# Projections of K and V dealt out over the first iteration of a transformer layer

## What was changed

The projections ahead of iteration 0 are cut to Q of chunks 0 and 1 and K of chunk 0, with x(1) transposed behind Q of chunk 0. K of chunk 1 and V of both chunks become jobs between the steps of iteration 0, on TensorE and, for their copies, on ScalarE. The product with the values waits for the two halves of its own tile's V instead of a whole chunk's. The mask is loaded ahead of the value weights, and x(2) as soon as the value weights are in; VectorE expands W2 in step 3 of iteration 0, and GpSimd adds the bias of chunks 1 to 4 later.

```diff
--- before.py
+++ after.py
@@ -61,16 +61,17 @@
 
 def pool_jobs():
 
-    jobs = [("X1", 0, 0), ("X1", 0, 1), ("X1", 1, 0), ("X1", 1, 1)]
-    jobs += [(k, c, j) for k in ("Q", "K", "V") for c in range(2) for j in range(4)]
-    for n in range(NIDX):
+    jobs = [("X1", 0, 0), ("X1", 0, 1)] + [("Q", 0, j) for j in range(4)]
+    jobs += [("X1", 1, 0), ("X1", 1, 1)] + [("Q", 1, j) for j in range(4)] + [("K", 0, j) for j in range(4)]
+    jobs += [("K", 1, 0), ("K", 1, 1), ("V", 0, 0), ("V", 0, 1), ("K", 1, 2), ("K", 1, 3), ("V", 0, 2), ("V", 0, 3)]
+    jobs += [("V", 1, 0), ("V", 1, 1), ("V", 1, 2), ("BP", 0, 0), ("BP", 0, 1), ("V", 1, 3), ("PJ", 0, 0), ("PJ", 0, 1)]
+    for n in range(1, NIDX):
         a, b, z = n + 1, n - 1, n - 2
         order = [("Q", a, 0), ("WO", z, 0), ("WO", z, 1), ("Q", a, 1), ("Q", a, 2), ("WO", z, 2), ("Q", a, 3),
                  ("WO", z, 3), ("K", a, 0), ("PJ", b, 2), ("PJ", b, 3), ("K", a, 1), ("K", a, 2), ("K", a, 3),
-                 ("V", a, 0), ("BP", n, 0), ("BP", n, 1), ("V", a, 1), ("V", a, 2), ("WI", b, 0), ("PJ", n, 0),
+                 ("V", a, 0), ("V", a, 1), ("V", a, 2), ("WI", b, 0), ("PJ", n, 0),
                  ("PJ", n, 1), ("W2", b, 0), ("V", a, 3)]
-        jobs += [j for j in order if (j[1] == 0 if j[0] == "BP" else 0 <= j[1] < NIDX)
-                 and not (n == 0 and j[0] in "QKV")]
+        jobs += [j for j in order if 0 <= j[1] < NIDX]
     z = NIDX - 1
     jobs += [("WO", z - 1, j) for j in range(4)]
     jobs += [("WI", z, 0), ("PJ", z, 2), ("PJ", z, 3), ("W2", z, 0), ("WO", z, 0), ("WO", z, 1)]
@@ -252,11 +253,12 @@
             for i in range(TPC):
                 load_x(1, i)
             sp.wait_ge(m_wv, 16)
+            for i in range(TPC):
+                load_x(2, i)
             sp.dma_start(bpb[:, :], d_bproj.unsqueeze(0).broadcast_to([128, C])).then_inc(m_sm, 16)
             sp.wait_ge(m_wp, 16)
-            for c in (2, 3):
-                for i in range(TPC):
-                    load_x(c, i)
+            for i in range(TPC):
+                load_x(3, i)
 
             def x1_t(c, i):
 
@@ -327,9 +329,9 @@
             pool.dma_start(ident[:, :], d_ident).then_inc(m_id, 16)
             pool.dma_start(into(wqkv, 3 * C, 0, C), by_dc(d_wqkv, 0, C)).then_inc(m_wq, 16)
             pool.dma_start(into(wqkv, 3 * C, C, 2 * C), by_dc(d_wqkv, C, 2 * C)).then_inc(m_wk, 16)
-            pool.dma_start(into(wqkv, 3 * C, 2 * C, 3 * C), by_dc(d_wqkv, 2 * C, 3 * C)).then_inc(m_wv, 16)
             pool.dma_start(mask[:, :], d_mask).then_inc(m_mk, 16)
             pool.dma_start(eye[:, :], d_eye).then_inc(m_eye, 16)
+            pool.dma_start(into(wqkv, 3 * C, 2 * C, 3 * C), by_dc(d_wqkv, 2 * C, 3 * C)).then_inc(m_wv, 16)
             pool.dma_start(into(wproj, C, 0, C), by_dc(d_wproj, 0, C)).then_inc(m_wp, 16)
             pool.dma_start(into(win, 128, 0, 128), by_dc(d_win, 0, 128)).then_inc(m_wf, 16)
             pool.dma_start(wout[:, :], d_wout).then_inc(m_wu, 16)
@@ -363,15 +365,17 @@
                                         tmp[:, 2 * VA_W + w0:2 * VA_W + w0 + 4 * SLOT]).then_inc(m_fv)
 
             pool.wait_ge(m_bpd, 2)
-            for c in range(2):
-                for i in range(TPC):
-                    add_bias(c, i)
+            for i in range(TPC):
+                add_bias(0, i)
             for n in range(NIDX):
                 far_values(TPC * n)
+                if n in (1, 2):
+                    for i in range(TPC):
+                        add_bias(2 * n - 1, i)
                 far_values(TPC * n + 1)
-                if n + 2 < NIDX:
+                if n and n + 2 < NIDX:
                     for i in range(TPC):
-                        add_bias(n + 2, i)
+                        add_bias(2 * n if n < 3 else n + 2, i)
 
 
         @block.vector
@@ -490,11 +494,6 @@
             dve.tensor_copy(view(xT2, 0, (128, NDC), (1, 128)), view(col, BV, (1, NDC), (0, 128))).then_inc(m_bvt)
             pad_q(0)
             pad_q(1)
-            dve.wait_ge(m_eye, 16)
-            for ic in range(8):
-                w2 = dve.tensor_scalar(w2exp[:, ic * 128:(ic + 1) * 128], eye[:, :], col[:, W2C + ic:W2C + ic + 1],
-                                       None, OP.mult)
-            w2.then_inc(m_w2x)
             dve.wait_ge(m_mk, 16)
 
             for n in range(NIDX):
@@ -511,6 +510,12 @@
                             pad_q(TPC * n + 1)
                         if prev:
                             ln2_norm(TPC * (n - 1))
+                    if s == 3 and n == 0:
+                        dve.wait_ge(m_eye, 16)
+                        for ic in range(8):
+                            w2 = dve.tensor_scalar(w2exp[:, ic * 128:(ic + 1) * 128], eye[:, :],
+                                                   col[:, W2C + ic:W2C + ic + 1], None, OP.mult)
+                        w2.then_inc(m_w2x)
                     if s == 1 and prev2:
                         resid2(n - 2, 0)
                         resid2(n - 2, 1)
@@ -671,23 +676,29 @@
             for i in range(TPC):
                 x1_copy(0, i)
             ln1_rstd(1)
+            for j in range(4):
+                q_copy(0, j)
             for i in range(TPC):
                 x1_copy(1, i)
-            for c in range(2):
-                for j in range(4):
-                    q_copy(c, j)
-            for c in range(2):
-                for j in range(4):
-                    k_copy(c, j)
+            for j in range(4):
+                q_copy(1, j)
+            for j in range(4):
+                k_copy(0, j)
             act.wait_ge(m_const, 3)
-            for c in range(2):
-                for j in range(4):
-                    v_copy(c, j)
 
             for n in range(NIDX):
                 nxt, ahead, prev = n + 1 < NIDX, n + 2 < NIDX, n >= 1
                 for s in range(16):
                     exp_p(16 * n + s)
+                    if n == 0 and s in (0, 1, 3, 4):
+                        k_copy(1, (0, 1, 3, 4).index(s))
+                    if n == 0 and s == 2:
+                        v_copy(0, 0)
+                        v_copy(0, 1)
+                    if n == 0 and s in (5, 6):
+                        v_copy(0, s - 3)
+                    if n == 0 and s in (7, 8):
+                        v_copy(1, s - 7)
                     if s in (0, 1, 2, 3) and nxt and n:
                         q_copy(n + 1, s)
                     if s == 7 and prev:
@@ -697,15 +708,15 @@
                     if s == 10:
                         if ahead:
                             ln1_rstd(n + 2)
-                        if nxt and n:
-                            v_copy(n + 1, 0)
+                        if nxt:
+                            v_copy(n + 1, 0 if n else 2)
                     if s == 11 and nxt:
                         far_exp(TPC * (n + 1))
                         if n:
                             v_copy(n + 1, 1)
                     if s == 12:
-                        if nxt and n:
-                            v_copy(n + 1, 2)
+                        if nxt:
+                            v_copy(n + 1, 2 if n else 3)
                         if prev:
                             s_copy(n - 1)
                     if s == 14 and nxt:
@@ -834,7 +845,7 @@
                 nd = min(2, qg_of(t) + 1)
                 pe.wait_ge(m_mask, s + 1)
                 if hp == 0:
-                    pe.wait_ge(m_ve, 4 * (t // TPC) + 4)
+                    pe.wait_ge(m_ve, 2 * t + 2)
                     if t:
                         pe.wait_ge(m_on, t)
                 if hp == 6 and t % TPC and t + TPC < NTL and FART[t + TPC + 1]:
@@ -924,21 +935,18 @@
                           stop=True).then_inc(m_wo)
 
             pe.wait_ge(m_id, 16)
-            for c in range(2):
-                for i in range(TPC):
-                    x1(c, i)
+            for i in range(TPC):
+                x1(0, i)
             pe.wait_ge(m_wq, 16)
-            for c in range(2):
-                for j in range(4):
-                    q(c, j)
+            for j in range(4):
+                q(0, j)
+            for i in range(TPC):
+                x1(1, i)
+            for j in range(4):
+                q(1, j)
             pe.wait_ge(m_wk, 16)
-            for c in range(2):
-                for j in range(4):
-                    k(c, j)
-            pe.wait_ge(m_wv, 16)
-            for c in range(2):
-                for j in range(4):
-                    v(c, j)
+            for j in range(4):
+                k(0, j)
             pe.wait_ge(m_const, 3)
 
             for n in range(NIDX):
@@ -964,6 +972,16 @@
                             q(n + 1, s)
                         if prev2:
                             w_out(n - 2, s)
+                    if n == 0 and s in (0, 1, 3, 4):
+                        k(1, (0, 1, 3, 4).index(s))
+                    if n == 0 and s == 2:
+                        pe.wait_ge(m_wv, 16)
+                        v(0, 0)
```

(13 more changed lines are left out.)

## What the kernel has to compute

```python
# attention, 16 heads of 64
h = layernorm(x)
q, k, v = split(h @ W_qkv + b_qkv)
attn = where(fenwick_mask, q @ k.T * 64 ** -0.5, -inf)
x = x + softmax(attn) @ v @ W_proj + b_proj
# feed-forward
s = layernorm(x) @ Win + bin_
hid = relu(s[..., None] * W1 + b1)
g = einsum('btmh,mh->btm', hid, W2) + b2
x = x + g @ Wout + bout
```

## Baseline

| engine | busy us | share of the span |
|---|---|---|
| TensorE, matmuls | 639.0 | 88% |
| TensorE, weight loads | 448.1 | 62% |
| VectorE | 513.1 | 71% |
| ScalarE | 378.2 | 52% |
| GpSimd | 340.7 | 47% |

### Its profile

How to read it: one execution, slowest core, us unless ns; L and a number is a source line. 1 busy time by engine, 2 the same in 40 slices (tenths; PEclk the granted TensorE clock), 3 DMA queues, 4 the chain that set the end, 5 groups by cost and what they waited for, 6 DMA issues and landing times.

```text
span 722.2 us, 17673 instructions; the slowest of 8 cores (719.9 to 722.2 us)
## 1 busy us (share of the span) xinstructions
PE 639.0 (88%) x5598; PEld 448.1 (62%) x5660; DVE 513.1 (71%) x868; ACT 378.2 (52%) x873; POOL 340.7 (47%) x477
## 2 busy tenths in 40 slices
PE   1699679999999999998999999999999999998574
PEld 0584356676767676675766676676757676675342
DVE  4310677777787878888776767776777978877764
ACT  2344335656565554656464664656564654656262
POOL 3000192524266685758581131624255785756740
PEclk9999799999999999999999999999999999999786
DMA  8999341342534243254524342342445163220321
GB/s 180 165 163 151 120 59 32 57 136 44 147 60 131 47 100 107 44 146 46 146 50 129 74 126 66 77 114 49 143 60 147 31 107 99 61 74 17 102 73 74
DMA packets 110504, 67.82 MB, mean 94 GB/s; under 512 B 97679, under 2 KB 97807, under 8 KB 110416
## 3 DMA queue, kind: packets, MB, share of 16 engines
q1 hardware_dynamic: 104688, 57.71, 33.2%
q0 software_dynamic: 5728, 8.98, 8.5%
HBM read 35.29 MB, written 16.78 MB: 72 GB/s over the span
## 4 chain that ended last, share of the span: by engine, by line
PE 55%; DVE 23%; issue 11%; ACT 7%; DMA 3%; DVEq 1%; ACTq 0%; SPq 0%
PE p_job L797 21%; PE p_job L888 10%; PE p_job L813 8%; PE p_sc L828 5%; DVE s_obuf L438 4%; DVE s_bs L382 4%; PE p_o L848 3%; ACT s_pm L635 3%; DVE s_pm L428 2%; DVE s_x L447 2%; DVE s_ebuf L420 2%; DVE s_qZ L407 2%; DMA s_xT<-s_xn 2%; DVE s_bs L450 2%; ACT s_kT L616 2%
## 5 line engine op out<-in xcount | busy, mean ns | idle before, releaser
L355 POOL TENSOR_TENSOR s_tmp<-s_vaug,s_sct 128x264 bf16<-128x264 bf16 x272 | 177.0, 685 | 194.5 <-PE p_o L879 194.5
L797 PE MATMUL p_job<-s_xT,s_wqkv 128*128 128x256 bf16 x2048 | 245.0, 275 | 8.2 <-ACT s_qT L608 4.9
L428 DVE TENSOR_TENSOR s_pm<-s_pm,s_mask 128x512 bf16<-128x512 bf16 (+1 forms) x256 | 145.8, 570 | 121.1 <-ACT s_pm L635 118.6
L797 PEld LDWEIGHTS p_job<-s_xT,s_wqkv 128*128 128x128 bf16 x2048 | 195.7, 98 | 36.0 <-issue 12.2
L635 ACT ACTIVATE s_pm<-p_sc 128x512 bf16<-128x512 f32 (+1 forms) x256 | 148.1, 581 | 68.6 <-PE p_o L848 51.3
L342 POOL TENSOR_TENSOR s_x<-s_x,s_bpb 128x256 f32<-128x256 f32 x128 | 102.6, 835 | 156.9 <-DVE s_bpb L531 78.9
L813 PE MATMUL p_job<-s_wqkv,s_xT 128*128 128x512 bf16 x483 | 114.4, 379 | 1.5
L888 PE MATMUL p_job<-s_wproj,s_oT 128*128 128x512 bf16 x465 | 110.6, 379 | 3.1 <-DVE s_pm L428 0.8
L848 PE MATMUL p_o<-s_vaug,s_pm 128*128 128x66 bf16 x992 | 73.1, 195 | 30.4 <-DVE s_obuf L438 24.7
L828 PE MATMUL p_sc<-s_qZ,s_kT 128*128 128x256 bf16 x496 | 97.8, 278 | 2.0 <-ACT s_pm L635 1.9
L608 ACT ACTIVATE s_qT<-p_job,s_col 128x256 bf16<-128x256 f32 x128 | 53.6, 471 | 79.3 <-PE p_job L797 57.3
(11 more groups left out here) (80 smaller groups left out, 500.4 us busy)
## 6 DMA issues: line engine op xcount, KB each, us to landing
s_x<-x SPq DMA_DIRECT2D x32, 512.0 KB, 4.5
y<-s_x SPq DMA_DIRECT2D x31, 512.0 KB, 3.0
s_wqkv<-wqkv POOLq DMA_DIRECT2D x3, 2048.0 KB, 35.0
s_wproj<-wproj POOLq DMA_DIRECT2D x1, 2048.0 KB, 62.9
s_xT<-s_xn SPq DMA_TRANSPOSE x59, 3.1
s_bpb<-bproj SPq DMA_DIRECT2D x1, 512.0 KB, 10.0
y<-s_x SPq DMA_DIRECT2D x2, 256.0 KB, 2.2
s_oT<-s_obuf SPq DMA_TRANSPOSE x31, 3.1
```

The lines of the kernel that those rows point to most:

```text
L355: pool.tensor_mul(tmp[:, j * VA_W + w0:j * VA_W + w0 + 4 * SLOT], vaug[:, v0 + w0:v0 + w0 + 4 * SLOT], view(sct, (t % TPC) * 48 + j * 16 + ...
L428: dve.tensor_tensor(pm[:, p0:p0 + w], pm[:, p0:p0 + w], mask[:, 0:w], OP.min).then_inc(m_mask)
L797: t = pe.matmul(b[:, k * CH:(k + 1) * CH], wqkv[:, w:w + 128], xT[:, x0:x0 + CH], start=(k == 0 and d == 0), stop=(k == 1 and d == NDC - 1))
```

## Forecast, written ahead of the run

In the first 97 us TensorE's order of work was taken as the bound. Earlier Q, dealt-out K and V and a bias product ending near 77.5 instead of 86.3 us start iteration 1 some 9 us earlier: 718.2 us, range 714.5 to 722.5.

## Timing with the edit

The edit saved 0.54% of the run time.

The changed kernel takes 723.99 us (median of 4 runs, 723.04 to 724.45), the kernel before 727.47 us beside it: a ratio of 0.9946, 95% interval 0.9924 to 0.9967. That is 3.5 us faster, where 9.2 us were forecast, and outside the range. Beside the last experiment the ratio was measured again: 0.9939 (0.9915 to 0.9964).

The account below looks back on a forecast made before the run.

Parts of the forecast that it names:

- the sign: Whole kernel: the change makes it faster, chance 0.93, against 0.04 for within 0.2% and 0.03 for slower.
- the start of Q at 19 us: Front of the kernel: Q of chunk 0 starts once its weights are in, near 19 us instead of 26.5 us.
- the forecast's plan: Ahead of iteration 1: scores from 45 us, K groups until 52 us, bias product from 74 us to 77.5 us.
- the chain through VectorE behind the bias product: Between bias product and iteration 1: VectorE and the transposes, 86.3 to 97.3 us before, stay as they are.
- the forecast's own sum: Front: Q of chunk 1 from about 30 to 37.5 us, K of chunk 0 to 45 us, K groups to 52 us.
- Two errors that cancelled: Iteration 0: TensorE reaches the bias product near 72 us; its weights, delayed 4 to 6 us by x(2), land at 74 us.
- The danger named: Iteration 0: TensorE starves, 21 us of K and V work become 42 us, time about 739 us; slower had chance 0.03.

Follow-up runs that it names:

- the last experiment: The changed kernel with x(1) transposed ahead of Q of chunk 0 again, run beside the changed kernel on one chip: 0.9901 of the kernel before, median 721.2 us.

## Afterwards

### Why the prediction had the sign but not the size

**The main cause.** The gain was 3.5 us instead of 9 us because TensorE cannot begin with Q before the query weights are in, at 25.1 us, and the forecast had put that at 19 us. The new order at the front, x(1) behind Q of chunk 0, was to bring that early start; without it the order is a loss of some 3 us, paid out of what the dealing out wins. Two runs show it. With Q of chunk 0 multiplied by the identity, so that nothing waits for the query weights there, the kernel took 0.9879 of the time before instead of 0.9946. With x(1) put back in front, everything else as changed, iteration 1 started at 90.4 us instead of 93.9 us and the time was 0.9901 of before, beside 0.9939 for the changed kernel on the same chip.

**The step that failed** was the start of Q at 19 us. It was an estimate by the spacing of the other landings as the forecast lists them: 35.0 us for the keys, 51.5 us for the values and 69.0 us for the projection weights are 16.5 and 17.5 us apart, and one such step ahead of 35.0 us is some 18 to 19 us. But the 35.0 us is counted from the issue of the keys, and the other two from the start of the span. The true value stood in the trace of the kernel before. Its tile view of the weights shows the issue of the queries at 2.3 us and of the keys at 3.2 us (first and last start), and the shortest, median and longest time to landing of the three loads:

```profile
L328 POOL DMA_DIRECT2D s_wqkv<-wqkv x1: 925/925/925, 2.3 to 2.3; - x1
L329 POOL DMA_DIRECT2D s_wqkv<-wqkv x1: 908/908/908, 3.2 to 3.2; - x1
...
DMA to landing us min/median/max: 23.5/35.0/47.3
```

So the keys were in at 38.2 us, 13.3 us ahead of the values, and a step of that length gives 24.9 us for the queries. Issue and shortest landing give 25.8 us. Nor are the steps all equal: on one core of the changed kernel the weights came at 25.1, 37.7, 51.6 and 70.9 us, so 12.6, 13.9 and 19.3 us apart.

25.8 us is just when TensorE began Q anyway (26.0 us, mean of the cores). In its timeline of the kernel before, the idle time ends with the wait for x(1), which VectorE normalizes:

```profile
24.60 1.86 PE L776 MATMUL p_job<-s_ident,s_xn 128*128 128x128 bf16 x16 [10.16 <-DVE s_xn L393]
```

This wait had hidden a second one, for the query weights, that ends at nearly the same moment. With the first gone, Q started 0.5 us earlier.

**Step by step**, in us, means of the cores:

| step | forecast | changed kernel | no wait for query weights |
|---|---|---|---|
| Q of chunk 0 starts | 19 | 25.5 | 15.2 |
| first score | 45 | 52.7 | 46.3 |
| first V group | 52 | 56.7 | 51.4 |
| bias product starts | 74 | 78.8 | 73.4 |
| bias product ends | 77.5 | 83.0 | 78.3 |
| first Q of iteration 1 | about 88 | 93.5 | 89.2 |

The last column follows the forecast's plan within 1.3 us behind its first row. It begins Q 4 us ahead of the plan, but that is lost again: on one core Q of chunk 1 starts at 28.5 us, once x(1) is there, and K of chunk 0 then waits 1.77 us for its weights. So the chain behind the query weights was read rightly: the value weights hold the first V group at 52 us, the chain through VectorE behind the bias product keeps its 11 us (10.6 us measured), and nothing later gives the gain back.

**What the late start cost.** Put into the forecast's own sum, a start at 25.5 us moves the first V group from 52 to about 55 us, since 3 us of the 6.5 us had been waiting time for the value weights. Most of the rest of the 4.7 us is the pace of the first matmuls: the 64 of Q of chunk 0 took 9.04 us behind 11.7 us of idleness, 1.6 us more than the 7.4 us forecast. The run without the wait has the slow start too (7.88 us for the first 48 matmuls of Q of chunk 0, 7.15 us for the 64 of Q of chunk 1), but there the waits for x(1) and the key weights come behind it. Two stretches of the changed kernel, on the same core (columns: stretch, its length, busy time and count of TensorE's matmuls and weight loads, VectorE, ScalarE and GpSimd, then the granted clock, the DMA share and GB/s) have 11 matmuls in the first 2 us and 21 later:

```profile
26.00:28.00 2.00, 2.00 (x11) 1.45 (x10) 0.00 (x0) 0.00 (x0) 0.00 (x0) 1.00 1.11 174
...
30.00:32.00 2.00, 2.00 (x21) 1.80 (x19) 0.00 (x0) 0.84 (x2) 0.00 (x0) 1.00 1.03 152
```

The granted clock reads 1.00 in both, so that the half pace is read from the counts here; that it is the lower clock is an inference, from the same count of 11 in 2 us in a stretch granted 0.50 (110 to 112 us) in the kernel before with x(1) alone moved behind Q of chunk 0.

**The order of x(1).** The forecast allowed 3 us for transposing and copying x(1), and that is what it takes: 1.06 us of transposes and 2.02 us in which TensorE waits for ScalarE's copies. What it missed is that they cost next to nothing before, because TensorE was idle then. On one core, against the kernel with x(1) put back in front: 1.0 us won by the earlier start, 3.1 us lost, and K of chunk 0 ends at 51.4 us where it ends at 49.4 us with x(1) in front. Moving x(1) behind Q of chunk 0, and nothing else, in the kernel before made it slower, 1.0089 (1.0057 to 1.0121); 3.1 us of that are lost in front of iteration 1.

**Two errors that cancelled.** The projection weights were forecast at 74 us, delayed by an estimated 4 to 6 us by x(2), and came at 70.9 us, 2 us later than before. From the first V group to the bias product the forecast had 20 us of work and 2 us of waiting for these weights; it took 22.0 us, with 2.8 us of waiting for VectorE's normalization of the first output. The bias product starts when TensorE gets there, and the weights are already in. So the right distance of 22 us was luck.

**The bias product** took 4.2 us (means of the cores), not 4.92 us as on the core read before and not the 3.5 us forecast: behind the same wait of 2.8 us it took 3.6 us on four cores and 4.5 to 5.0 us on the other four. On one of the latter the granted clock was 0.72 over it (79.5 to 84.5 us), on one of the former 1.00.

**The danger named**, that scores between the pieces starve TensorE and its clock falls to half, did not come: between 40 and 75 us all cores of the changed kernel were granted the full clock, against 0.96 to 0.99 before.

**Why the query weights come so late** is settled in part. With x(1) held back until they are in, they came 3.6 us earlier, so the 1 MB of x(1), loaded at the same time, accounts for that much. The Trainium skill, in "DMA: Bandwidth & Descriptors" under "Issuing engines are not separate DMA queues", says that transfers started by different engines run on the same 16 DMA engines and interleave; that run agrees, as a load issued by SyncE delays one issued by GpSimd by 3.6 us. What x(0) and the other transfers add was not tried.

### What to carry to other kernels

Before a wait is taken away, look for the second wait that ends at about the same time; here the landing of the weights at 25.8 us stood behind a start at 26.0 us, and a median over several loads does not show the first one, but the shortest of the three does. A time to landing counts from the issue: add the issue before setting it beside times from the start of the span. Work that sits in the idle time ahead of a late load is free; moved behind the load it costs its full length, with the copies that follow it. When a change joins two steps, price each alone: here the dealing out with x(1) in front was worth 5 to 7 us (0.9927 and 0.9901), and the new order took back about 3 us.

### What was not expected of the hardware

A short wait can cost more than its length, but need not. With x(1) behind Q of chunk 0 alone, a group of 16 matmuls shortly behind a wait of 2.36 us took 3.57 us, while the granted clock fell to 0.50 (110 to 112 us); behind a wait of 2.49 us nine us earlier on the same core such a group took 1.91 us. The Trainium skill, in "TensorE: Matmul & The Clock Gate" under "What's actually happening", gives two levels of the clock, 1.2 and 2.4 GHz; the two durations, a factor of 1.87 apart, agree with it.

The granted clock of the profile can miss the start of a kernel: it read 1.00 where the first matmuls ran at 11 in 2 us, half of the 21 in 2 us that followed.

Cores with the same program and the same amount of work end apart, and the metric is the slowest of them: on one chip the spans of one execution lay 3.1 to 11.1 us apart in ten executions of the changed kernel and 3.1 to 10.8 us in sixteen of the kernel before, so the spread is not the change's. The last stretch is one place where cores part: with x(1) behind Q of chunk 0 alone the slowest core took 63 us from the first mask of the last iteration on, at a granted clock of 0.71, where the same core number took 58 us at 0.79 in the kernel before. What makes the clock differ there is not shown.

A load of x of 1 MB, in two halves, that ran beside the key weights landed 8 to 12 us after its issue, and it delayed the query weights by 3.6 us when it was issued right behind them (2.45 us on SyncE, 2.3 us on GpSimd).
